# Dense attention scores of a four-layer graph network: the last 256 columns of each step bounded and multiplied on GpSimd, with three score buffers

## The reference, cut to the layer that the change touches

There are 3125 nodes of 128 features and 100000 edges. Four graph layers follow one another, each added to its input; the change acts in the second.

## Time and profile before

| | before |
|---|---|
| time, median of 3 | 2860.88 us (2860.21 to 2862.56) |
| profiled execution, its time | 2861.19 us |
| profiled execution, its span | 2859.4 us |
| granted TensorE clock, mean | 0.891 |
| TensorE busy over the span | 2445.1 us (86%) |
| VectorE busy | 1669.8 us (58%) |
| ScalarE busy | 1258.1 us (44%) |
| GpSimd busy | 768.8 us (27%) |

### The profile page before, as it was taken

The page is one execution under the profiler, slowest core; times in us unless marked ns, Lnnn a source line. Parts: engine busy times, 40 slices in busy tenths (PEclk is TensorE's granted clock), DMA queues, the critical chain, the costliest instruction groups (busy, mean ns, idle before and its releaser), DMA issues. The chain is left out here.

```text
span 2859.4 us, 39224 instructions
## 1 busy us (share of the span) xinstructions
PE 2445.1 (86%) x13968; PEld 1995.5 (70%) x13968; DVE 1669.8 (58%) x3517; ACT 1258.1 (44%) x3207; POOL 768.8 (27%) x848
## 2 busy tenths in 40 slices
PE   4899999799999988877887888778788787788699
PEld 3899999645454578766777777777777777777344
DVE  4999999400000179966666666666666676665300
ACT  2899999400000078733333443334333443343400
POOL 2000000000000000035555555555555555551000
PEclk7999999999999989978788888888888878887799
DMA  3344444786969465433334333433433433432386
GB/s 89 91 134 134 139 139 139 247 282 226 322 225 335 138 118 114 81 106 105 103 106 120 113 106 109 127 103 105 130 108 103 127 106 108 122 110 74 111 275 197
DMA packets 450138, 409.29 MB, mean 143 GB/s; under 512 B 198650, under 2 KB 346980, under 8 KB 449930
## 3 DMA queue, kind: packets, MB, share of 16 engines
q1 hardware_dynamic: 406116, 298.75, 34.5%
q0 software_dynamic: 38656, 106.27, 12.8%
q10 hardware_dynamic: 5158, 1.61, 0.3%
HBM read 275.48 MB, written 110.58 MB: 135 GB/s over the span
## 5 line engine op out<-in xcount | busy, mean ns | idle before, releaser
L1598 POOL DMA_INDIRECT l_kv_rows<-rows_kv,src_i x784 | 741.0, 945 | 619.6 <-PE psum L1751 357.6
L1783 PE MATMUL psum<-w_onehot,w_lo_weighted 128*128 128x200 f32 (+5 forms) x1960 | 501.8, 415 | 14.9 <-issue 14.8
L1783 PEld LDWEIGHTS psum<-w_onehot,w_lo_weighted 128*128 128x128 f32 x1960 | 444.0, 247 | 71.6 <-issue 21.8
L1774 PE MATMUL psum<-l_onehot,l_exp_scores_messages 128*128 128x64 f32 x1568 | 253.5, 288 | 224.0 <-issue 222.9
L1052 PE MATMUL psum<-l_dense_in,l_h_rows 128*128 128x512 f32 (+1 forms) x1050 | 418.9, 548 | 15.6 <-DMA l_dense_in<-dense_w 15.6
L1774 PEld LDWEIGHTS psum<-l_onehot,l_exp_scores_messages 128*128 128x128 f32 x1568 | 226.5, 208 | 235.0 <-issue 233.9
L712 PE MATMUL psum<-w_onehot,w_lo_weighted 128*128 128x200 f32 (+5 forms) x1960 | 374.3, 337 | 4.6 <-DVE w_onehot L685 4.6
L1636 ACT COPY w_columns<-psum 128x400 f32<-128x400 f32 x196 | 95.2, 486 | 623.1 <-remote 606.7
L1682 DVE TENSOR_SCALAR w_onehot<-psum,blk_key 128x200 f32<-128x200 f32 (+5 forms) x980 | 363.0, 412 | 0.0
L712 PEld LDWEIGHTS psum<-w_onehot,w_lo_weighted 128*128 128x128 f32 x1960 | 336.0, 191 | 25.1 <-DVE w_onehot L685 4.7
L731 ACT ACTIVATE w_lo_weighted<-w_lo,blk_w 128x128 f32<-128x128 bf16 x980 | 312.2, 415 | 10.3 <-DVE w_lo L682 10.1
(11 more groups left out here) (278 smaller groups left out, 2842.2 us busy)
## 6 DMA issues: line engine op xcount, KB each, us to landing
l_dense_in<-dense_w SPq DMA_DIRECT2D x120, 1280.0 KB, 6.2
dense_w<-w_columns SPq DMA_DIRECT2D x25, 1600.0 KB
dense_w<-w_columns SPq DMA_DIRECT2D x12, 3200.0 KB, 12.4
counts<-w_count_columns SPq DMA_DIRECT2D x25, 800.0 KB
l_kv_rows<-rows_kv,src_i POOLq DMA_INDIRECT x784
l_q_window<-rows_q SPq DMA_DIRECT2D x196, 32.0 KB
rows_kv<-w_columns SPq DMA_DIRECT2D x5, 640.0 KB, 3.3
l_dense_in<-dense_w SPq DMA_DIRECT2D x20, 132.5 KB, 2.3
```

Source lines behind the costliest of these rows:

```text
L1598: pool.indirect_dma_start(out=KV[:, k, t, :], out_offset=None, in_=t_kv, in_offset=bass.IndirectOffsetOnAxis(ap=srcI[:, g, t:t + 1], axis= ...
L1774: last = nc.tensor.matmul(s[:, W:2 * W], EX[:, g % 2, t, :], OH[:, g % 3, t, :], start=(t == 0), stop=(t == TILES - 1))
L1783: last = nc.tensor.matmul(B_PS[j % 2][:, a:a + n], BLW[:, j % SL, t, :], BOH[:, j % SL, o:o + n], start=(t == 0), stop=(t == TB - 1), skip ...
```

```diff
--- before.py
+++ after.py
@@ -1174,9 +1174,12 @@
                 A2S = sb("l1_dst_attn_scaled", [P, NB])
 
                 PARTS = {0: [(0, 4), (4, 8), (12, 13)], NB - 1: [(0, 12), (12, 8), (20, 5)]}
-                E1, E2, SM = (sb(f"l1_{s}", [P, 2, 13 * P]) for s in ("exp_1", "exp_2", "scores_d"))
+                E1, E2 = (sb(f"l1_{s}", [P, 2, 13 * P]) for s in ("exp_1", "exp_2"))
+                SM = sb("l1_scores_d", [P, 3, 13 * P])
                 live.extend(counts_stored)
                 d_cin, d_st = pair("l1d_counts_in", 3), sem("l1d_rows_stored")
+
+                d_hi, d_sp, SIDE = sem("l1d_bounded_pool"), sem("l1d_scored_pool"), 2 * P
                 d_e, d_m, d_s, d_o, d_zero, d_a2, d_out = (sem(f"l1d_{s}") for s in ("exps", "maxed", "scored", "summed", "zero", "attn_scaled", "out"))
 
                 def place(b):
@@ -1198,6 +1201,7 @@
                         for b in range(NB):
                             if b >= 3:
                                 sp.wait_ge(d_s, upto[b - 3])
+                                sp.wait_ge(d_sp, upto[b - 3])
                             sp.dma_start_transpose(CIN[:, b % 3, :], counts_v[:, P * b:P * b + P]).then_inc(d_cin[b % 3], 16)
                             if b == 2:
                                 sp.dma_start(t_l1.rearrange("(b p) d -> p b d", p=P), HR1[:, :, :]).then_inc(d_st, 16)
@@ -1222,23 +1226,34 @@
                         V.memset(ZERO[:], 0.0).then_inc(d_zero, 1)
                         V.tensor_scalar(A2S[:, :, None], HR1[:, :, D + 1:D + 2], 0.2, None, ALU.mult).then_inc(d_a2, 1)
                         for i, (b, b0_, n) in enumerate(steps):
-                            q, m = i % 2, n * P
+                            q, k, m = i % 2, i % 3, n * P
                             dve.wait_ge(d_e, i + 1)
-                            if i >= 2:
-                                dve.wait_ge(d_o, i - 1)
-                            V.scalar_tensor_tensor(out=SM[:, q, 0:m], in0=E2[:, q, 0:m], scalar=E_MIN, in1=E1[:, q, 0:m],
+                            if i >= 3:
+                                dve.wait_ge(d_o, i - 2)
+                            V.scalar_tensor_tensor(out=SM[:, k, 0:m], in0=E2[:, q, 0:m], scalar=E_MIN, in1=E1[:, q, 0:m],
                                                    op0=ALU.max, op1=ALU.max).then_inc(d_m, 1)
                             dve.wait_ge(d_m, i + 1)
                             if b0_ == 0:
                                 dve.wait_ge(d_cin[b % 3], 16 * (b // 3) + 16)
-                            V.scalar_tensor_tensor(out=SM[:, q, 0:m], in0=SM[:, q, 0:m], scalar=E_MAX, in1=CIN[:, b % 3, b0_ * P:b0_ * P + m],
-                                                   op0=ALU.min, op1=ALU.mult).then_inc(d_s, 1)
+                            V.scalar_tensor_tensor(out=SM[:, k, 0:m - SIDE], in0=SM[:, k, 0:m - SIDE], scalar=E_MAX,
+                                                   in1=CIN[:, b % 3, b0_ * P:b0_ * P + m - SIDE], op0=ALU.min, op1=ALU.mult).then_inc(d_s, 1)
 
                         dve.wait_ge(d_o, len(steps))
                         for k in range(4):
                             V.tensor_copy(OACC[:, 3 * k:3 * k + 3, 0:D + 1], three(k)).then_inc(d_out, 1)
                         for bank, at, lo, hi in place(NB - 1):
                             V.tensor_copy(OACC[:, NB - 1, lo:hi], ps[bank][:, at:at + hi - lo]).then_inc(d_out, 1)
+
+                    @block.gpsimd
+                    def _(pool):
+                        for i, (b, b0_, n) in enumerate(steps):
+                            k, m = i % 3, n * P
+                            pool.wait_ge(d_m, i + 1)
+                            nc.gpsimd.tensor_scalar(SM[:, k, m - SIDE:m], SM[:, k, m - SIDE:m], E_MAX, None, ALU.min).then_inc(d_hi, 1)
+                            pool.wait_ge(d_hi, i + 1)
+                            pool.wait_ge(d_cin[b % 3], 16 * (b // 3) + 16)
+                            nc.gpsimd.tensor_tensor(SM[:, k, m - SIDE:m], SM[:, k, m - SIDE:m],
+                                                    CIN[:, b % 3, (b0_ + n) * P - SIDE:(b0_ + n) * P], ALU.mult).then_inc(d_sp, 1)
 
                     @block.tensor
                     def _(pe):
@@ -1246,9 +1261,11 @@
                         for b in range(8):
                             nc.tensor.matmul(ps[b], ZERO[:, 0:P], ZERO[:], start=True, stop=False, skip_group_check=True)
                         for i, (b, b0_, n) in enumerate(steps):
-                            q = i % 2
+                            q = i % 3
                             pe.wait_ge(d_s, i + 1)
                             for k in range(n):
+                                if k == n - SIDE // P:
+                                    pe.wait_ge(d_sp, i + 1)
                                 for bank, at, lo, hi in place(b0_ + k):
                                     last = nc.tensor.matmul(ps[bank][:, at:at + hi - lo], SM[:, q, k * P:(k + 1) * P], HR1[:, b, lo:hi],
                                                             start=False, stop=False, skip_group_check=True)
```

## The result

| | before | after |
|---|---|---|
| time, median | 2861.72 us (10 runs, 2858.07 to 2866.45) | 2876.90 us (9 runs, 2872.99 to 2885.16) |
| ratio, 95% interval | | 1.0055 (1.0043 to 1.0066) |
| profiled execution, its span | 2859.4 us | 2875.4 us |
| stage: start of the first score pass to start of the last matmul | 1023.5 to 1210.4, 186.9 us | 1020.7 to 1219.7, 199.0 us |
| VectorE busy over the span | 1669.8 us | 1682.7 us |

The change lost 15 us where 36 were forecast. The stage itself grew by 12.1 us.

The account below looks back on a forecast made before the run. VectorE was taken as the bound: a step of 3.6 - 0.27 + 1.1 = 4.4 us, 40 us more over the steps, about 36 after gaps, giving 2897 us, range 2846 to 2916.

Parts of the forecast that it names:

- What sets the pace: Second layer's stage, 1023 to 1210 us: VectorE sets the pace, two passes making some 3.6 us a step, 52 steps.
- The saving: VectorE's second pass: 256 columns fewer take off 0.27 us a step, 14 us in all.
- all 14 us would be gained: The stage, if GpSimd's 1.1 us a step is hidden beside VectorE: 2847 us; faster was given 0.22.
- Turns: VectorE's two-SBUF-input passes and GpSimd's SBUF-reading operations would take turns, not run side by side; VectorE's step becomes 4.4 us.
- the size of the hold: GpSimd's two operations each step: bound 0.45 us plus product 0.65 us, 1.1 us added in full to VectorE's step.
- gaps: VectorE's steps in the stage: a little of the added 40 us falls into gaps, leaving about 36 us.
- The third buffer: Score buffers of the stage: a third lets TensorE wait for GpSimd without holding VectorE; gains under 1 us itself.

## Why the forecast had the right sign and more than twice the loss

**The main cause.** VectorE sets the pace of this stage: in a 55 us window inside it, it was busy for 54.49 us before and 54.52 after. Its passes read two SBUF tensors, and GpSimd's two new operations, the upper bound and the product with the counts, read SBUF as well. While GpSimd reads, VectorE's next pass is held: 0.19 us a step for the bound and 0.35 us for the product, at 256 columns. Over 52 steps this is 28 us and the reason for the loss, against 14 us saved by taking 256 columns off VectorE's second pass. With the third score buffer, which alone shortened the stage by 2.5 us, the sum is -13.8 - 2.5 + 28.1 = +11.8 us, and the stage grew by 12.1 us (186.9 to 199.0), and by 12.0 in a second profile. The proof is by exchange: with GpSimd's two operations replaced by memsets of the same columns, the passes fell back to what their columns ask for and the kernel was faster than before (ratio 0.9953, about 14 us); with GpSimd doing the same two operations on tiles of its own beside the unchanged kernel, the passes grew by the same 0.19 and 0.35 us and the kernel was 23 us slower (1.0078).

**What sets the pace.** The prediction took VectorE as the bound, with 3.6 us a step, TensorE and ScalarE behind it. This held: in the changed kernel VectorE waits for neither, while TensorE still waits 33.3 us for VectorE's second pass and ScalarE 35.3 us for its first.

**The saving.** The prediction took 0.27 us off each step, 14 us in all, from 133 ns for 128 columns. Right: with the memsets the second pass took 1625 ns at 1408 columns, where 1891 - 266 = 1625. It also said that all 14 us would be gained if GpSimd cost nothing; the memsets came close, with a stage 12.6 us shorter than with the third buffer alone.

**Turns.** The prediction said that the two engines would take turns and not run side by side, though no row of the kernel before showed it. Right in kind. With the bound alone on GpSimd and the product left out, the operation began 0.05 us into a pass of 1.62 us, waited for its end and lengthened only the following pass, from 1.75 to 1.95 us. The Trainium skill, "SBUF — State Buffer", section "Who interferes with whom", says that a VectorE instruction with two SBUF inputs contends with a GpSimd instruction that reads SBUF and not with one that only writes it. The traces agree on both halves for these passes, the second by the memsets, which took 0.31 us inside a VectorE pass and lengthened none.

**The step that failed: the size of the hold.** The prediction charged VectorE with GpSimd's whole time for the two operations, estimated at 1.1 us a step, for 57 us over the stage before the saving. The hold measured was 0.54 us a step, 28 us. As a time of the operations themselves the estimate was low: beside an idle VectorE the bound takes 0.87 us (estimated at 0.45) and the product 0.67 (estimated at 0.65), 1.54 us together. Charged whole, these would have made 80 us. So it is luck that the low estimate brought the forecast nearer; what failed is that a GpSimd operation was taken to hold VectorE for all of its time. Of the bound's 0.87 us only 0.19 hold VectorE, and of the product's 0.67 us 0.35. What passes beside VectorE is not just a fixed start and end: at 512 columns the bound takes 1.51 us and holds for 0.41, the product 1.15 and 0.84. The same Trainium skill page, section "Terms", says of the shared port pair that it is held for the full instruction. The measurement differs and decides, for the bound above all: 0.19 of 0.87 us.

The prediction's own terms also add up to more than it wrote: 57 - 14 is 43 us, not 40, and from that it took off 4 us more for gaps. VectorE had only 0.5 us of gaps in 55 us, so no run shows such a credit. The sum of the forecast with the measured term would have been -14 + 28 - 2.5 = +12 us, 2873 us on the median of 2861 us, instead of 2897; 2876.90 was measured.

**The third buffer.** It was put at under 1 us and alone shortened the stage by 2.5 us. The wait for TensorE that the trace of the kernel before showed was 0.9 us; most of the rest lies in the handover between passes, which was a little shorter (7.20 us for two steps in place of 7.27). That the handover is shorter when VectorE need not wait for TensorE is likely and was not tested by itself.

**The rest.** The whole kernel lost 15.2 us by the medians (interval 12.3 to 18.9) and the stage 12. The 3 us between them lie in code that the change doesn't touch and weren't traced to a cause; the code ahead of the stage, untouched too, took 1020.7 us in one trace and 1023.8 in another of the same kernel. One candidate, a wait of TensorE behind the third layer of 10.6 us in place of 6.3, did not repeat, and with that wait at 6.3 us the changed kernel was still 14.7 us slower than the kernel before, in one execution of each.

**Left open.** Whether a VectorE pass with a single SBUF input would be held by GpSimd's reads was not tried. That one-input operations are not safe in general, the traces do show: a VectorE operation on 25 columns took 0.46 us beside a memset of GpSimd and 1.10 beside a longer one, where it took 0.12 alone. Fewer than 256 columns on GpSimd were not tried either.

## What to carry to other kernels

To move columns from a full VectorE to GpSimd, compare two rates and not the idle time of GpSimd: what a column costs VectorE in the pass (here 1.04 ns) and for how long GpSimd's reading of it holds VectorE (here 0.73 ns for an operation with one input and 1.38 for one with two, 2.1 ns in all). Here, at 256 columns, each moved column cost twice what it saved. At 512 it cost more still (1.25 us of hold against 0.53 saved by the same rate), so a smaller share may lose less than in proportion; whether a small enough one gains, no run shows. Memsets on GpSimd cost VectorE's two-input passes nothing, but one of them did hold a small one-input operation. And a busy share of 96% on the helping engine may be mostly waiting: its operations took 2.0 and 1.6 us where alone they took 0.87 and 0.67.

## What the runs showed of the hardware beyond what was expected

- A GpSimd operation that reads SBUF and meets a running two-input VectorE pass waits for its end and then delays the next pass. It doesn't slow the running one: with the bound alone the second pass stayed at 1625 ns at 1408 columns.
- The hold is shorter than the operation, in a different proportion for the two. For the bound it is 0.19 us of 0.87 at 256 columns and 0.41 of 1.51 at 512; for the product 0.35 of 0.67 and 0.84 of 1.15. The product, the shorter of the two when alone, holds VectorE longer.
- The hold grows with the elements read. With one input it is 0.19 us at 256 columns and 0.41 at 512, a slope of about 0.85 ns a column; with two inputs 0.35 and 0.84 us, 1.9 ns a column. The Trainium skill, "GPSIMD Engine Reference", section "Elementwise — side-by-side cycle accounting", gives 1.03 cycles an element for a light loop and about 2.6 for `tensor_tensor` with two inputs, at 1.2 GHz: estimates of 0.86 and 2.2 ns. The slope of the hold with one input agrees; the one with two is lower. The bound's own time doesn't agree: it grows by 2.5 ns a column (0.87 to 1.51 us).
- A memset on GpSimd left two-input VectorE passes as they were (1625 ns at 1408 columns), but a VectorE `tensor_scalar` of 25 columns that met one took 0.46 us, and beside a longer one 1.10, in place of 0.12, and ended with it.
